# Attention and expert layers on one core: the maxima over partitions behind the weight parts, a new order on every engine, and no filler matmuls at the start

**Profiler page.** How to read it: one execution, slowest core, us unless ns; L and a number is a source line. 1 busy time by engine, 2 the same in 40 slices (tenths; PEclk the granted TensorE clock), 3 DMA queues, 4 the chain that set the end, 5 groups by cost and what they waited for, 6 DMA issues and landing times.

```text
span 235.4 us, 2762 instructions
## 1 busy us (share of the span) xinstructions
PE 208.7 (89%) x918; PEld 163.4 (69%) x918; DVE 152.6 (65%) x283; ACT 98.9 (42%) x155; POOL 112.6 (48%) x87
## 2 busy tenths in 40 slices
PE   7989999999998979999800599999999999999990
PEld 3446777768877857888700488888888888888870
DVE  0689999998996369986203997796892633422231
ACT  2899999996533211502350012816216132222100
POOL 2324577989888679585014880621354820020000
PEclk9999999999999999999965599999999999999997
DMA  6999991216449899469940059846263021111005
GB/s 203 354 410 421 410 338 52 90 48 128 140 93 198 192 195 259 95 127 271 325 173 0 0 157 363 265 143 235 89 221 140 0 89 46 45 47 45 0 30 156
DMA packets 15202, 38.78 MB, mean 165 GB/s; under 512 B 2768, under 2 KB 2768, under 8 KB 14160
## 3 DMA queue, kind: packets, MB, share of 16 engines
q1 hardware_dynamic: 12080, 34.10, 40.8%
q0 software_dynamic: 2816, 4.20, 11.7%
q10 hardware_dynamic: 288, 0.26, 0.3%
HBM read 30.16 MB, written 8.40 MB: 164 GB/s over the span
## 4 chain that ended last, share of the span: by engine, by line
PE 44%; DVE 18%; issue 15%; DMA 10%; POOL 8%; ACT 3%; POOLq 0%; SPq 0%
PE bank L1690 25%; PE bank L1704 14%; POOL x_sb L819 4%; DMA y_table<-val 4%; DVE found L1254 3%; DVE top L1250 3%; DVE hexp L1225 3%; DVE val L1244 3%; DMA ff_row<-f_table,f_row 2%; DMA val<-in_ctx 2%; DMA x_sb<-y_table,ff_row 2%; POOL ff_row L807 2%; PE bank L1734 2%; PE bank L1677 1%; PE bank L1640 1%
## 5 line engine op out<-in xcount | busy, mean ns | idle before, releaser
L1690 PE MATMUL bank<-acts,ring 128*128 128x512 f32 x288 | 69.8, 399 | 14.9 <-DVE first_parts L1295 14.9
L1690 PEld LDWEIGHTS bank<-acts,ring 128*128 128x128 f32 x288 | 55.3, 193 | 26.8 <-DVE first_parts L1295 15.1
L794 POOL TENSOR_TENSOR ring<-ring_raw,ring 128x1024 fp32r<-128x1024 f32 x15 | 36.6, 2460 | 27.7 <-ACT ring L930 27.7
L1626 PE MATMUL bank<-wide,acts 128*128 128x512 f32 x192 | 48.9, 408 | 0.6 <-ACT bank L963 0.4
L1626 PEld LDWEIGHTS bank<-wide,acts 128*128 128x128 f32 x192 | 35.7, 188 | 12.3 <-issue 3.1
L1704 PE MATMUL bank<-ring,wide 128*128 128x512 f32 x144 | 34.5, 391 | 0.0
L930 ACT CAST ring<-ring_raw 128x1024 fp32r<-128x1024 f32 x24 | 24.5, 1053 | 16.2 <-DMA ring_raw<-in_down_t 9.3
L1704 PEld LDWEIGHTS bank<-ring,wide 128*128 128x128 f32 x144 | 26.9, 188 | 5.5
L819 POOL DMA_INDIRECT x_sb<-y_table,ff_row x16 | 25.8, 1613 | 8.1 <-issue 3.3
L1026 ACT CAST wide<-hexp 128x512 fp32r<-128x512 f32 x12 | 7.5, 621 | 42.0 <-DVE hexp L1304 42.0
L1651 PE MATMUL bank<-ring,first_xnT 128*128 128x512 f32 x96 | 23.0, 394 | 1.2 <-DVE first_xnT L1284 1.2
(11 more groups left out here) (87 smaller groups left out, 250.7 us busy)
## 6 DMA issues: line engine op xcount, KB each, us to landing
ring_raw<-in_gate_up_t SPq DMA_DIRECT2D x16, 512.0 KB, 6.4
ring_raw<-in_down_t SPq DMA_DIRECT2D x8, 512.0 KB, 8.0
x_sb<-in_x SPq DMA_DIRECT2D x4, 1024.0 KB, 16.4
y_table<-val SPq DMA_DIRECT2D x16, 256.0 KB, 3.5
out<-x_sb SPq DMA_DIRECT2D x16, 256.0 KB, 2.8
val<-in_x SPq DMA_DIRECT2D x4, 1024.0 KB
ctxT<-in_ctx_t SPq DMA_DIRECT2D x4, 256.0 KB, 8.0
wide_raw<-in_W_t SPq DMA_DIRECT2D x2, 512.0 KB, 8.3
```

The lines of the kernel that those rows point to most:

```text
L794: nc.gpsimd.tensor_tensor(ring[:, r % RING, LO, :], ring_raw[:, r % RING, LO, :], ring[:, r % RING, HI, :].bitcast(F32), ALU.subtract).the ...
L1626: last = nc.tensor.matmul(bank[Y_BANK[n]][:, :], hT[:, b % 2, c, w, t * P:(t + 1) * P], W1p[:, c, v, :], start=False, stop=(c == KC - 1 an ...
L1690: last = nc.tensor.matmul(bank[(UP_BANK if half else GATE_BANK)[KC * e + c]][:, :], ring[:, r % RING, w, col:col + P], xnT[:, (e - 1) % 2, ...
```

**Old kernel.**

| what | us |
|---|---|
| median of 3 runs | 237.5 (235.0 to 239.65) |
| the profiled execution, own time | 237.21 |
| its span, first to last instruction | 235.4 |
| TensorE busy | 208.7 |
| VectorE busy | 152.6 |
| GpSimd busy | 112.6 |
| ScalarE busy | 98.9 |

**Computes.**

```python
def gat_layer(x, adj, W, a_self, a_neigh, b):          # 8 heads of 64, N = 512
    feat = einsum('nf,hfo->hno', x, W)
    e = leaky_relu(attn_self[:, :, None] + attn_neigh[:, None, :], 0.2)
    e = e + -1e10 * (1.0 - adj)[None, :, :]
    out = einsum('hnm,hmo->hno', softmax(e), feat) + b[:, None, :]
    return elu(out.transpose(1, 0, 2).reshape(N, 512))
x = x + gat_layer(gat_layer(ctx, adj, W0, ...), adj, W1, ...)   # adj = layernorm(x), 4 batches
gate, up = einsum('bgeh,ehd->bged', layernorm(x), gate_up_proj) # 4 experts, 128 rows each a batch
x = x + einsum('bgei,eih->bgeh', silu(gate) * up, down_proj)
```

**Change tried.** Four things, all in one edit:

1. `all_maxima` moves on GpSimd from behind the last gather to behind the weight parts 9, 10 and 12 and the last inverses of the norm (`x2_inverse`).
2. All the `keep_on` calls at the start go (2 + 4 + 6 + 8 + 8 = 28 matmuls of 256 columns).
3. `h_below` of chunks 1 and 3 of batch 0 moves from VectorE to ScalarE; the other forms of `h_high`, `h_value` and `h_low` follow it.
4. The order of every engine's list, of the loads, the assignment of the eight banks, and the choice between VectorE and GpSimd for the low parts are drawn anew.

```diff
-        Y_BANK = (5, 1, 0, 7, 1, 5, 2, 0, 4, 1, 7, 4, 2, 1, 7, 5)
+        Y_BANK = (6, 4, 6, 5, 3, 4, 1, 5, 7, 6, 1, 2, 7, 2, 1, 2)
...
-        R_LO_DVE = (5, 7, 8, 15, 16, 17, 18, 19, 23)
-        H_LO_DVE = (0, 1, 2, 3, 13, 14, 15)
-        IN_LO_DVE = (5, 6, 10, 12, 14, 15)
+        R_LO_DVE = (1, 3, 5, 6, 7, 8, 11, 15, 19, 20, 23)
+        H_LO_DVE = (0, 1, 2, 3, 9, 10, 14, 15)
+        IN_LO_DVE = (4, 5, 6, 7, 8, 9, 10, 11)
+        BELOW_DVE = (0, 2)
...
             x2_inverse(2, 0)
-            gather(2, 3)
-            gather(3, 3)
+            r_low(9)
+            r_low(10)
+            x2_inverse(2, 2)
+            x2_inverse(3, 0)
+            x2_inverse(3, 2)
+            r_low(12)
             all_maxima()
-            x2_inverse(2, 2)
-            r_low(9)
-            inner_low(1, 0)
...
-                if b == 0:
-                    nc.scalar.mul(hT[:, 0, c, HI, :], hexp[:, c, :], -1.0).then_inc(h_hi, 1)
+                if n in BELOW_DVE:
+                    nc.scalar.mul(hT[:, b % 2, c, HI, :], hexp[:, n % HEXP, :], -1.0).then_inc(h_hi, 1)
...
             layer0(0, 0)
-            keep_on(2)
             layer0(0, 1)
-            keep_on(4)
             layer0(0, 2)
-            keep_on(6)
-            pe.wait_ge(h_made, 1)
             layer0(0, 3)
-            keep_on(8)
-            pe.wait_ge(h_made, 3)
             layer0(1, 0)
```

More of the change, by code:

```diff
@@ L1083, in _ @@
             seed(7)
-            seed(8)
+            h_below(2, 3)
+            h_high(2, 1)
+            y_exp_of(5)
             h_high(2, 2)
             r_high(3)
+            h_high(2, 3)
+            seed(8)
+            y_exp_of(6)
+            seed(9)
             r_high(4)
-            y_exp_of(5)
             r_high(5)
+            y_exp_of(7)
+            act.wait_ge(y_made, 7)
+            seed(10)
+            act.wait_ge(h_made, 12)
+            seed(11)
             r_high(6)
-            y_exp_of(6)
@@ L1146, in _ @@
             turned_xn(1, 3)
+            first_silu(3)
             silu_of(1, 0)
@@ L1462, in _ @@
             x2_moments(0, 1)
-            r_low(8)
-            normalize(0, 0)
-            y_value(12)
-            normalize(0, 1)
+            h_low(3, 3)
             find_top(3, 1)
@@ L1469, in _ @@
             find_row(3, 1)
+            normalize(0, 1)
             find_row(3, 2)
+            find_top(3, 3)
+            r_low(5)
+            y_value(12)
+            find_row(3, 3)
             y_value(13)
-            find_top(3, 3)
-            find_row(3, 3)
+            rows(3)
+            r_low(6)
+            x2_stats(0, 2)
             y_value(14)
-            rows(3)
-            turned_low(0, 0)
-            x2_stats(0, 2)
             x2_moments(0, 2)
+            r_low(7)
             y_value(15)
             turned_low(0, 1)
+            r_low(8)
             normalize(0, 2)
@@ L1511, in _ @@
             turned_low(1, 2)
+            turned_low(1, 3)
             x2_moments(2, 0)
-            turned_low(1, 3)
-            output(0, 1)
             x2_moments(2, 1)
-            small_maxima()
+            x2_stats(2, 2)
+            ctx_maximum()
+            x2_moments(2, 2)
             first_inner(3)
@@ L1564, in _ @@
             x_stats(2, 3)
-            r_low(17)
-            r_low(18)
-            r_low(19)
-            inner(2, 0)
+            inner(2, 1)
+            r_low(20)
+            inner_low(2, 1)
+            inner(2, 2)
+            inner_low(2, 2)
             x_stats(3, 0)
@@ L1793, in _ @@
+            pe.wait_ge(y_made, 16)
+            first_gate(1)
             pe.wait_ge(xnT_lo, 2)
-            first_up(0)
-            pe.wait_ge(y_made, 12)
-            first_gate(1)
             turn_xn(0, 2)
+            first_up(1)
+            turn_inner(0)
             pe.wait_ge(in_made, 1)
-            turn_inner(0)
-            first_up(1)
+            first_gate(2)
+            turn_inner(1)
+            first_down(0)
             pe.wait_ge(first_in_lo, 1)
-            first_gate(2)
+            first_up(2)
```

608 lines of the change are left out of this document (298 added, 310 removed).

**Outcome.** Faster: a run takes 6.6% less time than it did.

The changed kernel takes **220.9 us** (median of 4 runs, 220.06 to 221.65) against 237.1 us before (4 runs on the same chip, 235.0 to 239.65). The ratio is 0.934 with an interval of 0.926 to 0.943: 16 us less. The forecast was 221.7 us. The profiled execution of the changed kernel has a span of 219.7 us and, with the 1.8 us around it, a time of 221.5 us.

The account below looks back on a forecast made before the run. TensorE's list plus its standstills, chiefly a 14.9 us wait behind GpSimd's 16.7 us block, was taken to bound the kernel. Forecast: 237.2 - 14.9 - 2.2 + 1.6 = 221.7 us, range 216 to 228.

Parts of the forecast that it names:

- The cause of the hole and its going whole: Mid-kernel: TensorE's wait behind GpSimd's 16.7 us block goes whole, -14.9 us, and the slow group after it, -2.2 us.
- Where the block lies, and its slack: GpSimd's block after r_low(12), ending by about 141 us; r_low(13) ready at 145, slack 8 us before gate(2, 1).
- Nothing else late in that stretch: Around the old hole: weight tile 9, inverses and inner_low come in time; 0 us, bound 0 to +4.
- The fillers: Start: 28 short matmuls hold TensorE 2.8 us, but removing them is no plain gain since the first layer waits anyway.
- The front, +1.6: Up to the second turn_inner: hand-reckoned waits of 10.8 us against 9.2 before, +1.6 us, bounds -5 to +7.
- The end, 0: After TensorE's last group: the store ends the span 5.8 us behind TensorE, unchanged, 0 us (-0.3 to +0.2).
- One sign of being wrong: Prediction wrong if TensorE's busy slices between 20 and 75 us fall to 8 and below.
- The start gains: Front: hand reckoning pessimistic, the fillers' 2.8 us and another 2 come back; 215 to 218 us, 17 in 100.
- VectorE becomes the bound of the second layer: Second layer: +2.2 us of VectorE work and later gathers, or a clock fall without fillers; 225 to 230 us, 17 in 100.
- The block in somebody's way: Late small_maxima: GpSimd's block ends after 150 us and gate(2, 1) waits; 226 to 232 us, 6 in 100.
- Lock step with a bank: Second layer: tiles wait for recently used banks, about 1.6 us each over 12 tiles, 19 us; 239 us, 3 in 100.
- The change doesn't do what it says: GpSimd: the silent loading stays ahead of needed work; left at nothing beyond the third case, no chance of its own.

Follow-up runs that it names:

- e4: Kernel before with four more reductions over partitions back to back ahead of the two on GpSimd; single execution, 239.1 us.
- e1: Kernel before with only the maxima over partitions moved behind the last inverses of the norm; 222.4 us, ratio 0.935.
- e5: Changed kernel with one more reduction and a tiny addition ahead of the two reductions, so GpSimd changes kind four times; 222.1 us, ratio 0.936.
- e2: Kernel before with all 28 filler matmuls taken out, nothing else; 236.4 us, ratio 0.999.
- e3: Kernel before with the maxima moved late and all 28 fillers out, old orders kept; 222.0 us, ratio 0.938.
- e10: Changed kernel with 24 of the short filler matmuls put back, 8 and 16 at two places in the front; 220.9 us, ratio 0.935.
- e7: Changed kernel with ScalarE's first SiLU moved behind the last exponential, two table loads instead of four; 220.4 us, ratio 0.930.
- e6: Changed kernel with tile 2 of the second layer in bank 0 instead of 6 and its seed earlier on ScalarE; 221.0 us, ratio 0.934.
- e9: Changed kernel with three edits together: tile 2's bank and earlier seed, later first SiLU, earlier low part on GpSimd; 220.3 us, ratio 0.932.
- e8: Changed kernel with the low part h_low(2, 3) put ahead of the third pointer on GpSimd instead of behind the first gather; 219.2 us, ratio 0.926.
- e12: Changed kernel itself, unaltered, run again on the same chip; 220.5 us, ratio 0.933.
- e11: Changed kernel with the two reductions one step earlier on GpSimd, ahead of the last inverse and low part 12; 220.4 us, ratio 0.934.

**Why the prediction was right.**

By its own steps:

- **The cause of the hole and its going whole: shown.** The prediction read the 16.7 us as one block of GpSimd's that belongs to the reductions. e4 shows that it is two silences around any number of them, e1 that moving this line alone takes both the 14.9 us and the slow group with it (ratio 0.935, the whole change's 0.934). The terms -14.9 and -2.2 came out as they stood: no wait in their place, 2.72 us a group, clock 1.00.
- **Where the block lies, and its slack.** It was put between `r_low(12)` and `r_low(13)`, from about 124.5, ending by 141 at the latest. It is there: reductions at 129.4, the next operation at 139.9. The slack at `gate(2, 1)` was reckoned at 8 us; e5 measures 11.5, and the changed kernel's trace has 11.2 (`r_low(13)` ready at 142.4, its reader at 153.64). What made the reckoning short is the tile: I had it there at about 141 and ready at 145, and ScalarE's copy of it is done at 139.8. The block was put too late as well, a full 16.7 us behind `small_maxima`. The first silence began when `r_low(12)` ended at 122.9, ahead of VectorE's last maximum (124.25), and was partly over when that came, so that the tile's own copy was last and not the block.
- **Nothing else late in that stretch: right.** 27.0 of 27.0 and 25.0 of 25.0 us busy.
- **The fillers: right as far as it went**, no plain gain; e2 and e3 put them at nothing, and e10 at nothing the other way round. The price that the rival gave them, a clock that falls in the front, exists in the old order (the third slice of e2 and e3), where it is worth 0.4 us at the first group of `layer1`, and doesn't in the new one.
- **The front, +1.6: the sum right, its parts not.** By the second `turn_inner` the prediction had 10.8 us that are not work. The trace has 89.58 - 5.09 - 73.7 = 10.8. That it agrees to a tenth is luck: each of the eight waits in the list came out shorter. The first elus have 0.7 for 1.0, the first group 0.4 for 0.7, W1's low part 1.5 for 2.0. `seed(2)` has 1.0 for 2.5, since the chain over exp and value ran earlier than I had it and the seed waited only for ScalarE's weight copy ahead of it. `seed(6)` has none for 0.7, the low parts of batch 3 have 0.4 and 0.2 for 1.7 and 0.7, and `seed(15)` has 0.6 for 1.5. Together that is 4.8 us for 10.8. Three waits were missing: 1.2 us at 46.09, 1.0 at 62.71 (`first_xnT`) and 0.7 at 82.78 (`xn`). The last 3.1 us are in no wait: products and groups a little slower than the pace that I took for all of them. Eight sizes too large were made good by what was left out.
- **What the redrawn orders are worth.** The prediction gave them +1.6 and the experiments give them nothing that can be told: e3, which has the maxima moved and the fillers out but the old orders, takes 222.0 us (220.59 to 225.98), the changed kernel 220.9 and 220.5. The intervals of the ratios (0.932 to 0.945 against 0.926 to 0.943) leave room for 2 us or so.
- **The table loads.** Four, as said. ScalarE's timeline in the changed kernel:

```profile
67.49 0.60 ACT L991 ACTIVATE first_sil<-bank 128x512 f32<-128x512 f32 x1
68.11 1.28 ACT L965 ACT_TABLE_LOAD   x1
69.41 1.27 ACT L965 ACTIVATE yexp<-bank,minus_one 128x512 f32<-128x512 f32 x2
```

  The load at 68.11 starts 0.02 us behind the end of the SiLU (67.49 + 0.60), and the exponential 0.02 us behind the load. The Trainium skill, "ScalarE: Activation LUTs", section "What ACT_TABLE_LOAD costs", adds 1.38 us for a drain; the rows have the 1.28 us of the load and no room for the drain. e7, with two loads fewer, is 0.5 us under the changed kernel's 220.9 and 0.1 under its 220.5, which these runs can't tell from nothing; the rival with the drain wanted 1.5 to 2.5 us.
- **The end, 0: right**, 5.7 us against 5.8.
- **One sign of being wrong did show.** The prediction named slices of 8 and below between 20 and 75 us. The page of the changed kernel has an 8, two 7s and another 8 there (the slices from 22, 44, 60 and 71 us), where the kernel before has one 8 (from 71 us). They are the short waits above, and they cost no more than the +1.6 already held: by the second `turn_inner` the changed kernel is 1.5 us behind (89.58 against 88.04). The sign was drawn too tight for a forecast that itself had 10.8 us of waits in the front. The 2.5 us at the seed of tile 2 didn't come either. The rest came as named: no wait over 3 us, the hole behind `r_low(12)`, no fall of the clock, the second `turn_inner` at 89.58, four table loads.
- **The rivals.** *The start gains* is out: the front is 1.5 us longer, and fillers and seeds gave nothing. *VectorE becomes the bound of the second layer* is half true: VectorE has 31.9 us of 36 between 30 and 66, less than before (34.8), yet the chain of the changed kernel runs over it from 19 to 39.5 us, and e6 and e9 show TensorE's savings lost on a chain that goes over it. The last value is made at 77.6 us, 4.2 later than before (73.4; I had 78.9), and TensorE is dense from 90 us on all the same. *The block in somebody's way*: 11 us away. *Lock step with a bank*: not seen, the seeds cost 2.0 us in three waits, the longest 1.0, and taking that one out gained nothing (e6). *The change doesn't do what it says*: the silence did stay with the reductions and not with what is ahead of them.

The best kernel of the study is e8, 219.2 us, all six runs of which lie below all six of e12 (219.01 to 219.77 against 220.06 to 220.75). The two weren't run side by side, the intervals of their ratios overlap (0.922 to 0.929, 0.928 to 0.937), and by the traces about 0.5 us of the lead is an earlier start, so its gain is some 0.8 us by one trace each. It is the change and one more move on GpSimd, an operation that TensorE needs put ahead of one that stands behind a gather's input.

**What to carry to other kernels.**

When an engine is silent under "issue" for several us, look at what kind of operation stands on either side. Where GpSimd changes between elementwise operations and reductions over partitions, move the odd one to a point where the first reader of everything behind it is a block's length away, and put all of its kind there at once. Work out that distance from the reader's place in its own engine's list, not from the first use of a name. In a front where several engines pass tiles round, find the wait whose end doesn't move when earlier ones are taken out; removing an earlier one first gave nothing here (e6).

**What the runs showed of the hardware.**

- **The price of a change of kind on GpSimd varies a lot and is paid both ways.** Into the reductions: 8.70, 6.48, 10.53, 8.73, 5.76, 7.91 and 5.66 us; back to an elementwise operation: 7.19, 7.05, 6.79, 9.41, 7.72 and 8.55. The reductions themselves take 0.3 to 0.5 us when they follow each other (once 1.5, in e1). The three shortest silences on the way in (5.66, 5.76, 6.48) are those that began before VectorE's maxima were done, so waiting for the input isn't what makes them long, and in e11 the reduction ran 1.5 us behind its input: the change goes on while the input is still missing. Why the others differ is open. Between an elementwise operation and an indirect DMA of GpSimd's the rows show no such silence: 0.2 to 0.3 us. The Trainium skill, "GPSIMD Engine Reference", section "2.1 Instruction dispatch", has some 6 us with no visible instruction for the first call of a freshly loaded kernel (a routine of GpSimd's own, not the program), which is the nearest to these rows; they show a silence of that size at each such change, the way back too.
- **VectorE's scaling of a tile took 2.5 us in place of 0.54 while GpSimd ran low parts.** In e11, `xn` x2 is 0.98 us at 122.99, with GpSimd silent, and 4.85 us at 141.65, under a run of GpSimd's weight parts; the changed kernel has the same pair at 4.92 us (140.21), under such a run too. In e5, where GpSimd is silent at that time, the pair takes 0.98 us (138.53). The Trainium skill, "SBUF — State Buffer", section "Who interferes with whom", has an instruction of VectorE in a two-port mode and one of GpSimd block each other for the whole instruction over a shared pair of ports, and names this form (`tensor_scalar`) among those that can be in such a mode. The rows agree in size, 2.4 us a tile where a low part takes 2.4 to 2.5; the mode itself no row shows.
- **The granted clock says 1.00 where matmuls are slow.** In the changed kernel the first two matmuls of 512 columns in the chain take 1.72 us together (5.08), while four of the same form at 11.07 take 1.98. The stretch around the slow ones has this row:

```profile
4.90:7.00 2.10, 2.10 (x4) 0.98 (x3) 0.00 (x0) 0.21 (x2) 0.00 (x0) 1.00 0.98 322
```

  At the very start the column doesn't tell the pace. Whether it is the clock that halves it there no row says.
